# One mixed weight matrix for two softmaxes, and per-head key rows made on GpSimd

**Trace summary.** How to read it: one execution, slowest core, us unless ns; L and a number is a source line. 1 busy time by engine, 2 the same in 40 slices (tenths; PEclk the granted TensorE clock), 3 DMA queues, 4 the chain that set the end, 5 groups by cost and what they waited for, 6 DMA issues and landing times. The chain is left out here.

```text
span 1311.0 us, 22950 instructions
## 1 busy us (share of the span) xinstructions
PE 1217.7 (93%) x7848; PEld 1040.7 (79%) x7849; DVE 825.0 (63%) x1923; ACT 408.9 (31%) x651; POOL 395.9 (30%) x567
## 2 busy tenths in 40 slices
PE   3979999999999998999999999999599999997998
PEld 2858878878888887888887887888478888885776
DVE  2776565566665657657657666488844444446988
ACT  1132333343342334324424334342511111121222
POOL 2142221421420222232142142030533333325664
PEclk9669978999996998998998999697589999998999
DMA  9711102202101110210210210334345545538998
GB/s 242 297 18 34 18 0 66 34 1 66 34 1 49 33 18 1 82 17 1 71 29 1 66 34 1 108 57 129 112 144 162 166 160 163 165 129 281 356 363 298
DMA packets 63005, 131.18 MB, mean 100 GB/s; under 512 B 13896, under 2 KB 15080, under 8 KB 61704
## 3 DMA queue, kind: packets, MB, share of 16 engines
q1 hardware_dynamic: 45344, 94.18, 22.0%
q0 software_dynamic: 17584, 35.94, 10.0%
HBM read 77.19 MB, written 52.90 MB: 99 GB/s over the span
## 5 line engine op out<-in xcount | busy, mean ns | idle before, releaser
L809 PE MATMUL O<-V,PT 128*128 128x65 f32 x2560 | 358.4, 292 | 1.8 <-DVE ow L1327 1.8
L809 PEld LDWEIGHTS O<-V,PT 128*128 128x128 f32 x2560 | 342.3, 211 | 2.5 <-DVE ow L1327 2.0
L1067 ACT ACTIVATE PT<-pair 128x1024 f32<-128x1024 f32 (+3 forms) x256 | 179.2, 702 | 485.3 <-PE pair L789 484.5
L1301 DVE TENSOR_REDUCE M<-work 128x1 f32<-128x128 f32 (+3 forms) x256 | 117.8, 487 | 81.0 <-PE work L762 77.2
L976 PE MATMUL pair<-DPH,XGTH 128*128 x288 | 122.2, 424 | 4.6 <-DVE XGTL L1644 4.1
L1655 DVE TENSOR_SCALAR stage<-pair,GG 128x512 f32<-128x512 f32 x72 | 54.0, 751 | 109.4 <-PE pair L978 56.1
L977 PE MATMUL pair<-DPL,XGTH 128*128 x288 | 115.0, 399 | 0.0
L978 PE MATMUL pair<-DPH,XGTL 128*128 x288 | 114.9, 399 | 0.0
L785 PE MATMUL pair<-QA,KA 128*128 128x512 f32 (+3 forms) x256 | 108.9, 425 | 0.0
L702 PE MATMUL work<-ident,DP 128*128 128x128 f32 (+1 forms) x576 | 98.4, 300 | 10.7 <-ACT QB L1053 4.1
L788 PE MATMUL pair<-QG,KG 104*128 104x512 f32 (+3 forms) x256 | 108.2, 423 | 0.0
(11 more groups left out here) (234 smaller groups left out, 2381.7 us busy)
## 6 DMA issues: line engine op xcount, KB each, us to landing
y_d<-stage SPq DMA_DIRECT2D x72, 256.0 KB, 2.0
X<-in_L_attn_x SPq DMA_DIRECT2D x34, 256.0 KB, 4.3
xn_d<-XN SPq DMA_DIRECT2D x32, 256.0 KB, 4.1
upd_d<-PT SPq DMA_DIRECT2D x8, 1024.0 KB, 10.2
stage<-upd_d SPq DMA_DIRECT2D x16, 512.0 KB, 4.6
FA<-ao_d SPq DMA_DIRECT2D x32, 256.0 KB, 5.5
FX<-in_L_attn_x SPq DMA_DIRECT2D x32, 256.0 KB, 5.2
out<-FO SPq DMA_DIRECT2D x32, 256.0 KB, 4.6
```

The source lines that it names most:

```text
L809: last = pe.matmul(O[:, m, i * (DH + 1):(i + 1) * (DH + 1)], PT[h % 2][:, m, o:o + P], V[:, j, h // REP, :], start=j == 0, stop=j == i)
L1067: act.activation(PT[h % 2][:, :, SOFF[j]:SOFF[j] + w], pbank(part, name)[:, :, 0:w], ACT.Exp) \
L1301: dve.reduce_max(M[:, h, i:i + 1], wbank(part, name)[:, 0:P * (i + 1)], AX) \
```

**Timings so far.**

- median of 3 runs: 1336.0 us (1319.06 to 1363.54)
- profiled execution: 1312.99 us, its span 1311.0 us
- TensorE matmul (PE) busy: 1217.7 us, 93%
- TensorE weight load (PEld) busy: 1040.7 us, 79%
- VectorE (DVE) busy: 825.0 us, 63%
- ScalarE (ACT) busy: 408.9 us, 31%
- GpSimd (POOL) busy: 395.9 us, 30%
- mean granted clock of TensorE: 0.918

**Computes.**

```python
q, k, v = (x @ Wq, x @ Wk, x @ Wv)      # split into heads
q, k = (_apply_rope(q, cos, sin), _apply_rope(k, cos, sin))
scores = jnp.einsum('bhtd,bhsd->bhts', q, k) * scale
scores = jnp.where(causal, scores, NEG)
out = jax.nn.softmax(scores, axis=-1) @ v
qp = jnp.einsum('bhtd,hd->bht', q[..., :3], dirs)
kp = jnp.einsum('bhsd,hd->bhs', k[..., :3], dirs)
geo = qp[..., :, None] * kp[..., None, :]
geo = jnp.where(causal, geo, NEG)
geo_out = jax.nn.softmax(geo, axis=-1) @ v
out = out + scales * (geo_out - out)
```

**Modification.** The new kernel makes both score matrices once, with query rows on the partitions. ScalarE computes the exponentials with the negated row maximum as bias and sums each row as it goes. VectorE reads the maxima from the very scores that are then used, and adds the second weight matrix to the first, scaled by the ratio of the row sums. The mixed matrix is transposed on TensorE in blocks of 128 x 128, copied from PSUM by ScalarE, and multiplied with V once. The leading and the remaining part of Q and K now share one contraction of 128 rows (K is held twice, as `K1` and `K2`), so the scores take two matmuls per tile and the rank-one scores one. The projection goes through ScalarE to `QR` before the rotary step. The per-head rows `KG`, which VectorE made, are made on GpSimd from `KRX`, which has two buffers. Projections stand in heads 0 to 3. PSUM is divided anew: three score banks, two for transposed weights, one for the output, two for other work.

The diff, cut to its core:

```diff
-            def scores(part, n, h, j):
-                name = ("s", h, j)
-                w = T - P * j
-                v = h // REP
-                if j == 0:
-                    work_emptied(pe, part, ("qb", h))
-                    pe.wait_ge(kg_made, n * H + (h + 1))
-                    if h == 0:
-                        pe.wait_ge(qg_made, n * 3 + 3)
-                pair_wait(pe, pair_free, part, name)
-                dst = pbank(part, name)
-                st = slice(j * P, (j + 1) * P)
-                pe.matmul(dst[:, 0, 0:w], KA[:, v, st], QA[h % 4][:, j * P:T], start=True, stop=False)
-                pe.matmul(dst[:, 0, 0:w], KB[:, v, st], QB[h % 2][:, j * P:T], start=False, stop=False)
-                pe.matmul(dst[:, 0, 0:P], identb[:], maskT[:], start=False, stop=True)
-                pe.matmul(dst[:, 1, 0:w], KG[h % 2][:, st], QG[:, j * P:T], start=True, stop=False)
-                pe.matmul(dst[:, 1, 0:P], identb[:], maskT[:], start=False, stop=True) \
-                    .then_inc(psem(part, name, pair_full), 1)
+            def scores(g, group):
+                n, h = g // H, g % H
+                v = h // REP
+                if group == "s3":
+                    work_emptied(pe, qt_part(g), ("qt", h))
+                    if h % REP == 0:
+                        work_emptied(pe, tile_part(n), ("kh", v))
+                        work_emptied(pe, tile_part(n), ("kl", v))
+                emptied_scores(g, group)
+                bank = SG[BANK[group]]
+                for i, at_ in {"s3": ((3, 0),), "s2": ((2, 0),), "s01": ((1, 0), (0, 2 * P))}[group]:
+                    end = at_ + P * (i + 1)
+                    q = QT[g % 2][:, i * P:(i + 1) * P]
+                    pe.matmul(bank[:, at_:end], q, K1[:, v, 0:end - at_], start=True, stop=False)
+                    pe.matmul(bank[:, at_:end], q, K2[:, v, 0:end - at_], start=False, stop=False)
+                    last = pe.matmul(bank[:, end - P:end], identb[:], maskN[:], start=False, stop=True)
+                last.then_inc(sc_full, 1)
...
+            def rank_one(g, group):
+                n, h = g // H, g % H
+                if group == "g3":
+                    pe.wait_ge(kg_made, g + 1)
+                    if h == 0:
+                        work_emptied(pe, tile_part(n), ("tq",))
+                emptied_scores(g, group)
+                bank = SG[BANK[group]]
+                for i, at_ in {"g3": ((3, 0),), "g2": ((2, 0),), "g01": ((1, 0), (0, 2 * P))}[group]:
+                    end = at_ + P * (i + 1)
+                    pe.matmul(bank[:, at_:end], QG[n % 2][:, i * P:(i + 1) * P], KG[g % 2][:, 0:end - at_],
+                              start=True, stop=False)
+                    last = pe.matmul(bank[:, end - P:end], identb[:], maskN[:], start=False, stop=True)
+                last.then_inc(gs_full, 1)
...
+            def weight_rows(g, k):
+                pe.wait_ge(c_made, g * NI + (1, 2, 4)[k])
+                u = g * 3 + k
+                if u >= 2:
+                    pe.wait_ge(ct_made, u - 1)
+                at_ = (OFF[3], OFF[2], OFF[1])[k]
+                for j in range((4, 3, 3)[k]):
+                    last = tr(CB[u % 2][:, j * P:(j + 1) * P], PT[g % 2][:, at_ + j * P:at_ + (j + 1) * P])
+                last.then_inc(ct_full, 1)
...
+            def values(g, i):
+                n, h = g // H, g % H
+                if i == NI - 1 and g > 0:
+                    pe.wait_ge(ao_made, g)
+                pe.wait_ge(ct_made, g * 3 + {3: 1, 2: 2, 1: 3, 0: 3}[i])
+                for j in range(i + 1):
+                    o = OFF[i] + j * P
+                    last = pe.matmul(O[:, i, :], CTS[:, g % 2, o:o + P], V[:, n % 2, j, h // REP, :],
+                                     start=j == 0, stop=j == i)
                 if i == 0:
                     last.then_inc(o_full, 1)
...
+            def head(g):
+                b, h = g // H, g % H
+                n, full = b + 1, b < B - 1
+                more = g + 1 < NG
+                if more:
+                    scores(g + 1, "s3")
+                if g > 0:
+                    values(g - 1, 3)
+                weight_rows(g, 0)
+                if more:
+                    scores(g + 1, "s2")
+                if g > 0:
+                    values(g - 1, 2)
+                if more:
+                    rank_one(g + 1, "g3")
+                if g > 0:
+                    values(g - 1, 1)
+                    values(g - 1, 0)
+                if full and h < NI:
+                    transpose_x(n, h)
+                if h == (NI if full else 0):
+                    route_counts(b)
+                if full and h == 5:
+                    geo_rows(n)
+                if full and h >= 6:
+                    k_rows(n, h - 6)
+                weight_rows(g, 1)
+                if more:
+                    scores(g + 1, "s01")
+                    rank_one(g + 1, "g2")
+                weight_rows(g, 2)
+                if more:
+                    rank_one(g + 1, "g01")
+                if g + 2 < NG:
+                    q_rows(g + 2)
+                if full and h < NI:
+                    project(n, h)
+                if full and h == 6:
+                    geo_maxima(n)
...
+            def take_projection(n, i):
+                part = tile_part(n)
+                if n * NI + i >= 2:
+                    act.wait_ge(qk_made, n * NI + (i - 1))
+                work_wait(act, work_full, part, ("pa", i))
+                act.activation(QR[i % 2][:, 0:QC], wbank(part, ("pa", i))[:, 0:QC], ACT.Copy) \
+                    .then_inc(wsem(part, ("pa", i), work_free), 1)
+                work_wait(act, work_full, part, ("pb", i))
+                src = wbank(part, ("pb", i))
+                act.activation(QR[i % 2][:, QC:QC + KC], src[:, 0:KC], ACT.Copy)
+                act.activation(V[:, n % 2, i, :, :], src[:, KC:2 * KC].rearrange("p (v d) -> p v d", v=KVH), ACT.Copy)
+                act.activation(LG[:, i, :], src[:, 2 * KC:2 * KC + E], ACT.Copy) \
+                    .then_inc(wsem(part, ("pb", i), work_free), 1)
...
+            def exp_scores(g, i):
+                act.wait_ge(nm_made, g * NI + {3: 1, 2: 2, 1: 4, 0: 4}[i])
+                bank, at_ = {3: (0, 0), 2: (1, 0), 1: (0, 0), 0: (0, 2 * P)}[i]
+                w = P * (i + 1)
+                act.activation(PT[g % 2][:, OFF[i]:OFF[i] + w], SG[bank][:, at_:at_ + w], ACT.Exp,
+                               bias=NM[:, g % 2, i:i + 1], accum_out=LS[:, g % 2, 0, i:i + 1]).then_inc(l_made, 1)
...
+            def exp_rank_one(g, i):
+                n, h = g // H, g % H
+                if i == NI - 1 and h == 0:
+                    act.wait_ge(nmg_made, n + 1)
+                act.wait_ge(gs_full, g * 3 + {3: 1, 2: 2, 1: 3, 0: 3}[i])
+                bank, at_ = {3: (2, 0), 2: (1, 0), 1: (2, 0), 0: (2, 2 * P)}[i]
+                w = P * (i + 1)
+                act.activation(GT[:, g % 2, OFF[i]:OFF[i] + w], SG[bank][:, at_:at_ + w], ACT.Exp,
+                               bias=NMG[:, n % 2, i, h:h + 1], accum_out=LS[:, g % 2, 1, i:i + 1]).then_inc(l_made, 1)
...
+            def take_weights(g, k):
+                u = g * 3 + k
+                at_, w = ((OFF[3], 512), (OFF[2], 384), (OFF[1], 384))[k]
+                act.wait_ge(ct_full, u + 1)
+                act.activation(CTS[:, g % 2, at_:at_ + w], CB[u % 2][:, 0:w], ACT.Copy).then_inc(ct_made, 1)
...
+            def head(g):
+                b, h = g // H, g % H
+                n, full = b + 1, b < B - 1
+                more = g + 1 < NG
+                if full and 1 <= h <= NI:
+                    take_projection(n, h - 1)
+                if more:
+                    exp_scores(g + 1, 3)
+                take_weights(g, 0)
+                if more:
+                    exp_scores(g + 1, 2)
+                    exp_rank_one(g + 1, 3)
+                if full and h < NI:
+                    x_columns(n, h)
+                if full and h == 5:
+                    geo_copies(n)
+                if full and h >= 6:
+                    k_copies(n, h - 6)
+                take_weights(g, 1)
+                if more:
+                    exp_scores(g + 1, 1)
+                    exp_scores(g + 1, 0)
+                    exp_rank_one(g + 1, 2)
+                take_weights(g, 2)
+                if more:
+                    exp_rank_one(g + 1, 1)
+                    exp_rank_one(g + 1, 0)
+                if g + 2 < NG:
+                    rows(qt_part(g + 2), ("qt", (g + 2) % H), QT[g % 2][:], P)
+                if full and 2 <= h < NI + 2:
+                    leading(n, h - 2)
+                if full and h == H - 1:
+                    gate_exponential(n)
...
+            def one_head_rows(g):
+                n, h = g // H, g % H
+                if h == 0:
+                    work_emptied(pool, tile_part(n), ("tk",))
+                if g >= 2:
```

(176 more changed lines are left out.)

916 lines of the change are left out of this document (357 added, 559 removed).

**Effect.** New time over old: 1.040, so slower.

The changed kernel takes 1381.14 us (median of 4 runs, 1376.33 to 1383.69); the kernel before took 1345.16 us beside it (median of 4, 1319.06 to 1363.54). The ratio is 1.040, with a 95% interval of 1.028 to 1.052: slower by 4%, where a gain of about 4% was forecast. The ratio compares fast runs alone; the two slowest of the kernel before, 1354.33 and 1363.54 us, lie over 1.5% above its fastest and are not in it.

What follows compares the result with a forecast made beforehand. TensorE was taken to bound attention. Heads of 12 us with and 9 without a projection gave a mean of 11.5, about 12.1 with lower clock: 0.8 us saved on 64 heads, 50 us; predicted 1285 us, 8 in 10 between 1205 and 1350.

Steps and rivals of the forecast that it cites:

- About 12.1 with stretches at lower clock: Attention heads: mean of 11.5 us at full clock becomes about 12.1 us, saving 0.8 us on each of 64 heads, 50 us.
- a mean of 11.5 at full clock: Attention part: average time per head after the change, 11.5 us with TensorE at full clock.
- the other side: Attention heads: idle TensorE gets half clock more often, 13.6 us per head, 1380 us; slower by over 2% had chance 0.19.
- The removed work: TensorE, per head: 2.4, about 1.3 and 0.5 us removed, 1.2 us of transposes added; net 2.5 to 3 us less.
- Heads with a projection, 12 us at full clock: Attention heads with a projection: 12 us after the change, 2 us less than the 14.05 us before.
- Heads without a projection, 9 us at full clock: Attention heads without a projection: chain adds up to 9 us, as much as such a head cost before.
- two times 2 to 3 us: Two heads of each batch: rotary and routing work on VectorE adds 2 to 3 us.
- The sum of the chain: Ring tying consecutive heads, from last row sums to five exponentials: 9 us, with maximum 0.68 and mixing about 0.65 us.
- Key rows on GpSimd, off the path: GpSimd makes the key rows two heads ahead, so they are off the path between heads.

**Why the prediction was wrong.**

**The main cause: TensorE's clock.** The change takes work from TensorE and puts waits for VectorE and ScalarE between the heads. In heads 1 to 3, which have a projection, TensorE has enough work behind the waits and keeps its full clock. From head 4 on, which has none, it pauses for 1.7 to 3.3 us at a time, and the clock is granted at 1.2 GHz for much of the time until the projection of the next head 0: the heads take 15 to 16 us. Shown by experiment: when the changed kernel got products without use in just these pauses, the mean clock rose from 0.825 to 0.950 and the ratio to the kernel before fell from 1.040 to 0.998, although TensorE had more to do. The same products in heads that had their clock made the kernel slower (1454.6 us in one run), and putting them in one of the four heads only did not hold the clock in the others (1422.1 us in one run). So the whole measured loss is within what the clock costs. The Trainium skill describes this in "TensorE: Matmul & The Clock Gate", section "HAM oscillation — how this bites in real kernels": bursts of matmuls with waits between them let the clock drop and each burst then starts slow. The trace agrees, 0.61 of full clock in heads 6 and 7; the waits here are for VectorE and ScalarE, not for a transfer.

**"About 12.1 with stretches at lower clock": the step that failed.** The forecast added 0.6 us per head for lower clock to a mean of 11.5 at full clock. The mean of batches 1 to 7 came out at 785.2 / 56 = 14.0 us per head. Three batches of the filled kernels kept the full clock throughout and took 100.6 to 101.6 us, 12.6 to 12.7 us per head with the useless products still in them. So the clock cost at least 1.3 us per head, more than twice what was put in for it, and the forecast's mean at full clock was too low by at most 1.1 us. At 12.6 to 12.7 us per head batches 1 to 7 would have been about 40 us faster than the 748.1 us before (an estimate: 7 times 101 us are 707). The forecast took over the clock of the kernel before. Yet the same text had TensorE idle for about a third of a head without a projection (9 us of chain, 6 to 6.5 us of work): a clock that depends on what TensorE did just before had to be part of the likeliest case.

The trace of the kernel before held the warning. In each of its batches 1 to 7 TensorE waited once for over 2 us, and within 2 us after that the clock went to half; in the batch below it stayed there for 23 us, in which TensorE was busy for 22.9:

```profile
394.33 0.44 PE L760 MATMUL work<-KA,QA 128*128 128x384 f32 x1 [2.12 <-DVE M L1301]
```

```profile
397.00:420.00 23.00, 22.92 (x102) 19.94 (x102) 12.53 (x39) 6.14 (x11) 0.40 (x1) 0.50 0.05 20
```

The text did name the lost clock as the way to the other side, with 13.6 us per head and 1380 us, but gave a slowdown a chance of 0.19. That the time then came within 2 us of 1380 is partly luck: by the forecast's own count (first to last exponential over 64 heads) a head took 13.9 us, not 13.6, and the two profiled executions differ by 71 us, not by 45; the forecast's starting point, 1336 us, lay higher than the profiled 1313.

**The removed work: right.** The forecast took 2.5 to 3 us per head off TensorE. At full clock a head with a projection had 14.1 us of busy TensorE before and 11.5 us after.

**Heads with a projection, 12 us at full clock: right.** Heads 1 to 3 take 12.3 to 12.5 us, against 13.4 to 14.1 before. Head 0 took 16.2 us with the low clock in it, and 11.5 to 13.1 where the filling kept the clock full.

**Heads without a projection, 9 us at full clock: too low.** The forecast also held that such a head cost 9 us before. In batches 1 to 7 the four of them took 47.7 to 54.7 us together, 12.8 us each on average; only the last batch had heads of 9.0 to 9.5 us. After the change, at full clock with the pauses filled, the four took 48.9 to 49.3 us, so the new order gains at most a little there; in the last batch the first two heads took 10.0 to 11.2 us, longer than before. The gain of a batch at full clock lies in the heads with a projection. The mean of 11.5 was also not what the forecast's terms give: four heads of 12, four of 9 and two times 2 to 3 us make 11.0 to 11.3.

The sum of the chain (last row sum, first maximum, mixing, transposes, a copy, small scores, their maxima, exponentials) had one term too small and left others out. Mixing of 512 columns takes 0.75 us, not 0.65. The exponentials of 0.36 to 0.69 us were as forecast. Left out were the reciprocal and the ratio of the row sums (0.20 and 0.21 us), and ScalarE's second and third copy of transposed weights, which stand between the exponentials at 0.5 us each. Together that is about 1.5 us (an estimate: 0.1, 0.4 and 1.0), which makes 10.5 of the 9; the head below took 10.7 us. The heads with rotary or geometry work on VectorE took up to 13.7 us at full clock. The end of one head's chain, in the run with the copy of Q moved and the pause filled:

```profile
401.99 0.49 ACT L1108 ACTIVATE CTS<-cb 128x384 f32<-128x384 f32 x1
402.36 0.49 ACT L1100 ACTIVATE GT<-sg,NMG 128x256 f32<-128x256 f32 x1
402.81 0.39 ACT L1100 ACTIVATE GT<-sg,NMG 128x128 f32<-128x128 f32 x1
...
403.32 0.20 DVE L1334 RECIPROCAL RL<-LS 128x8 f32<-128x8 f32 x1 [1.09 <-ACT GT L1100]
403.44 0.64 DVE L1328 TENSOR_REDUCE NM<-sg 128x1 f32<-128x512 f32 x1
404.00 0.21 DVE L1340 SCALAR_TENSOR_TENSOR RR<-LS,hs,RL 128x4 f32<-128x4 f32 x1
404.25 0.75 DVE L1347 SCALAR_TENSOR_TENSOR PT<-GT,RR,PT 128x512 f32<-128x512 f32 x1
```

The first scores also waited for a copy of Q behind the last exponential. That was not worth what it seemed: with the copy moved early the ratio stayed at 1.041, because the mixing waits for the last row sum anyway.

**The last batch** was priced like the others. It has no projections at all, and in both kernels VectorE makes in it most of 16 sums of 128 x 1024 for the experts' weights, 2.0 us each. It went from 73.0 to 104.3 us, nearly half of the loss. With the pauses filled it took 87.7 us, so at least 17 us of its 31 are the clock's. Some 15 us remain at nearly full clock, part of them the filling's own time. That the rest comes from those sums, which now stand between the maxima and the mixing of consecutive heads, is read from VectorE's busy time (10.4 of 13.5 us in such a head) and was not tried.

**Key rows on GpSimd, off the path: right.** TensorE never waited for them, and with them back on VectorE the ratio was 1.046 (1.041 to 1.050), the same within the intervals.

**What stays open.** No kernel kept the clock in every head, and none kept it without useless products. The three batches that did keep it say that the new order is then faster in batches 1 to 7; in the last batch it was slower in every run. Filled, the whole kernel is level with the kernel before, which itself lost clock (mean 0.918).

**What to carry to other kernels.**

When a change takes work off TensorE and leaves a wait in its place, price the stretch a second time at half clock before calling it a gain: here 2.6 us less work per head (of 14.1) went with four heads of 14.8 us on average, where the old order took 12.8 us for the same four. Look in the trace of the kernel before for waits that already cost it the clock: one of 2.1 us per batch stood there, with half clock behind it. Look also at where the other work stands: projections packed into four of eight heads kept three of those at 2.4 GHz and left the others bare. A quick test for a clock loss is to fill the pause with products nobody reads; if the kernel gets faster with more work, and slower with the same products where the clock is full, the clock was the cause.

**What the runs showed of the hardware.**

- The granted clock fell after single pauses far shorter than a head. In the kernel before it fell about 2 us after one of 2.12 us, the only one of over 1 us in its batch. In the kernel after it fell in the second of two pauses of 2.43 and 3.34 us, and in one pause of 2.09 us, below. With head 4 filled it fell just after one of 2.48 us.
- Once low, it stayed at half for long stretches in which the records show TensorE busy without a break: for the 11 us below, and but for 0.1 us in the 23 us of the kernel before. What keeps it low there no run here shows.

```profile
528.97 0.80 PE L766 MATMUL sg<-K,QT 128*128 128x512 f32 x1 [2.09 <-ACT QT L1054]
```

```profile
530.00:541.00 11.00, 11.00 (x51) 9.91 (x51) 3.67 (x9) 4.51 (x10) 0.00 (x0) 0.50 0.01 1
```

- A small one-source cast on VectorE can last as long as a GpSimd instruction beside it. In the kernel after, the cast of 1.25 us below ends within 0.05 us of GpSimd's subtraction; its median is 1.24 us, where the casts of this size took 0.17 to 0.18 us in the kernel before. VectorE is busy without a break from it to the mixing, so it lengthened the 3.34 us pause. With the key rows back on VectorE it was still 1.24 us, so the key rows do not do it. Not every small instruction is held: the scaling at 498.05 took 0.17 us beside the key rows.

```profile
496.73 1.28 POOL L543 TENSOR_TENSOR DP<-DP 128x512 f32<-128x512 f32 x1
496.80 1.25 DVE L1282 CAST TQ<-QN 128x32 fp32r<-128x32 f32 x1
497.97 0.17 DVE L1283 CAST TK<-TK 128x32 fp32r<-128x32 f32 x1
497.99 1.58 POOL L570 TENSOR_SCALAR KG<-KRX,onehot 24x512 fp32r<-24x512 f32 x1
498.05 0.17 DVE L1284 TENSOR_SCALAR TK<-TK 128x32 f32<-128x32 f32 x1
```

The Trainium skill says in "GPSIMD Engine Reference", section "Specifications", that GpSimd shares its SBUF interfaces with VectorE, and names contention with VectorE instructions in a 2-port performance mode or with two SBUF inputs. The cast has one input, and no run here shows which mode it ran in; that VectorE was held up beside GpSimd agrees with the trace, 1.25 us against 0.17.
